# Second layer of a two-layer transformer: one PSUM bank a batch, probabilities scaled by a diagonal product, ten contexts ahead

## What was changed

`f_ps` becomes three banks, one a batch, and holds x3, the attended values, the bias and the linear part one after the other; x4 is read from it and is no longer stored. VectorE's product and sum of `attended` goes. The 1/sum of the softmax is put on a diagonal (ScalarE, two 128x128 activations a batch) that multiplies the probabilities as they are transposed, a matmul in place of a transpose. The bias comes in by a matmul of a row of ones, twice a batch, in place of ScalarE's copy. Keys and transposed context share a bank, and the transposition of context n + 1 now comes after the values of n. Ten contexts instead of seven are made ahead of the cycles; the order of the cycles' lists changes on all engines and they reach one cycle further. The loads of the accumulator are issued further ahead.

```diff
-        g_bank = ps("c_g_ps", [P, 512])
-        g_ps = g_bank[:, 0:KC * CTX].rearrange("p (k c) -> p k c", k=KC)
+        g_ps = ctxT_bank[:, 256:256 + KC * CTX].rearrange("p (k c) -> p k c", k=KC)
-        o_ps = ps("c_o_ps", T2)
-        f_ps = ps("c_f_ps", T2)
+        f_ps = [ps(f"c_f_ps{i}", T2) for i in range(RING)]
-        CYCLES = range(-3, B + 3)
-        EARLY = 7
+        CYCLES = range(-4, B + 4)
+        EARLY = 10
...
             for n in range(RING):
                 load_x2(n)
+            for n in range(CTX_RING, CTX_RING + 4):
+                load_context(n)
             for s, value in past["added"]:
                 sp.wait_ge(s, value)
             for n in range(RING):
                 load_acc(n)
-            for n in range(CTX_RING, B):
+            for n in range(CTX_RING + 4, B):
                 load_context(n)
...
             for c in CYCLES:                       # gpsimd
-                scale_back(c - 2)
-                inverse_std(N4, c - 1, s_xn4)
-                inverse_std(N3, c + 1, s_xn3)
+                inverse_std(NA, c + 3, s_x3)
+                inverse_std(N3, c + 2, s_xn3)
                 to_blocks(c - 1)
-                inverse_std(NA, c + 3, s_x3)
+                inverse_std(N4, c, s_xn4)
+                scale_back(c - 1)
...
-            def attended(n):
-                dve.reciprocal(rs[i][:], psum_[i][:]).then_inc(s_rs, 1)
-                for u in range(2):
-                    j = dve.scalar_tensor_tensor(out=x4[i][:, u, :], in0=o_ps[:, u, :],
-                                                 scalar=rs[i][:, u:u + 1], in1=x3[n % RING][:, u, :],
-                                                 op0=ALU.mult, op1=ALU.add)
+            def inverse_sums(n):
+                dve.wait_ge(s_e, n + 1)
+                ge(dve, s_dg, n - 1)
+                dve.reciprocal(rs[n % 2][:], psum_[n % 2][:]).then_inc(s_rs, 1)
...
             for c in CYCLES:                       # vector
                 bounded(c)
-                stats_acc(c + 3)
                 residual(c + 2)
+                inverse_sums(c)
+                stats_x3(c + 2)
+                centre(c + 3)
                 scales(c - 1)
-                stats_x3(c + 2)
-                attended(c)
+                stats_acc(c + 4)
                 stats_x4(c)
-                centre(c + 3)
...
+            def diagonals(n):
+                act.wait_ge(s_rs, n + 1)
+                ge(act, s_pT_p, n - 1)
+                for u in range(2):
+                    j = act.activation(dg[n % 2][:, u, :], ident[:], ACT.Identity,
+                                       scale=rs[n % 2][:, u:u + 1])
+                j.then_inc(s_dg, 1)
-            def lay_bias(n):
-                act.copy(f_ps[:], fb[:].unsqueeze(1).broadcast_to(T2)).then_inc(s_fb, 1)
             for n in range(EARLY):                 # scalar
-                keep_context(n + 1)
                 keep_keys(n)
                 keep_values(n)
+                keep_context(n + 1)
             for c in CYCLES:
-                n = c + EARLY
-                exps(c)
-                normalise_x4(c - 1)
-                if late(n + 2):
-                    keep_keys(n + 2)
-                keep_probsT(c)
-                normalise_x3(c + 1)
-                keep_result(c - 2)
-                lay_bias(c - 1)
-                if late(n + 3) and n + 3 > EARLY:
-                    keep_context(n + 3)
-                round_blocks(c - 1)
-                keep_xnT(c + 1)
-                if late(n + 1):
-                    keep_values(n + 1)
-                keep_xdT(c - 1)
+                exps(c - 1)
+                normalise_x4(c - 2)
+                diagonals(c - 1)
+                keep_result(c - 4)
+                keep_probsT(c - 1)
+                keep_xdT(c - 3)
+                keep_xnT(c)
+                normalise_x3(c + 1)
+                round_blocks(c - 2)
+                n = c + 11
+                if late(n):
+                    keep_keys(n)
+                    keep_values(n)
+                    if n + 1 < B:
+                        keep_context(n + 1)
...
             def start_result(n):
-                pe.wait_ge(s_x4, n + 1)
-                pe.wait_ge(s_fb, n + 2)
+                pe.wait_ge(s_x3, n + 1)
+                ge(pe, s_o, n - 2)
-                pe.matmul(f_ps[:].rearrange("p u d -> p (u d)"), ident[:], x4[n % 2], start=False, ...)
+                pe.matmul(f_ps[n % RING][:].rearrange("p u d -> p (u d)"), ident[:], x3[n % RING], start=True, ...)
             def linear(n):
                 for u in range(2):
+                    pe.matmul(f_ps[n % RING][:, u, :], ones[0:1, :], fb[0:1, :],
+                              start=False, stop=False, skip_group_check=True)
                     for k in range(KC):
...
             def turn_context(n):
-                ge(pe, s_ctxT, n)
+                ge(pe, s_g, n)
             def keys(n):
-                ge(pe, s_g, n)
             def turn_probs(n):
-                pe.wait_ge(s_e, n + 1)
+                pe.wait_ge(s_dg, n + 1)
-                    j = pe.transpose(pT_ps[:, u, :], pr[n % 2][:, u, :], ident[:])
+                    j = pe.matmul(pT_ps[:, u, :], pr[n % 2][:, u, :], dg[n % 2][:, u, :],
+                                  start=True, stop=True)
             def weigh(n):
-                ge(pe, s_x4, n)
-                    j = pe.matmul(o_ps[:, u, :], pT[n % 2][0:CTX, u, :], vv[n][0:CTX, :],
-                                  start=True, stop=True)
+                    j = pe.matmul(f_ps[n % RING][:, u, :], pT[n % 2][0:CTX, u, :], vv[n][0:CTX, :],
+                                  start=False, stop=True, skip_group_check=True)
...
             for n in range(EARLY):                 # tensor
-                turn_context(n + 1)
                 keys(n)
                 values(n)
+                turn_context(n + 1)
...
             for c in CYCLES:
-                n = c + EARLY
-                turn_probs(c)
-                linear(c - 2)
-                weigh(c)
-                turn_rows(c + 1)
-                if late(n + 4) and n + 4 > EARLY:
-                    turn_context(n + 4)
-                start_result(c - 1)
-                scores(c + 1)
-                turn_quantised(c - 1)
-                if late(n + 3):
-                    keys(n + 3)
-                if late(n + 2):
-                    values(n + 2)
+                turn_quantised(c - 3)
+                turn_probs(c - 1)
+                start_result(c - 1)
+                weigh(c - 1)
+                scores(c)
+                linear(c - 3)
+                turn_rows(c + 1)
+                n = c + 11
+                if late(n):
+                    keys(n)
+                    values(n)
+                    if n + 1 < B:
+                        turn_context(n + 1)
```

More of the change, by code:

```diff
@@ L1827, in second_phase @@
         pT = ring("c_probsT", [P, 2, P], n=2)
-        x4, xn4 = ring("c_x4_", T2, n=2), ring("c_xn4_", T2, n=2)
+        xn4, dg = ring("c_xn4_", T2, n=2), ring("c_diagonal", [P, 2, P], n=2)
         am, sc, rsc = (ring("c_amax", [P, 2 * NB], n=2), ring("c_scale", [P, 2 * NB], n=2),
@@ L1834, in second_phase @@
         tie = sb("c_tie", [P, 1])
+        ones = sb("c_ones", [P, P])
         class Norm:
@@ L1896, in second_phase @@
         s_pT = sem("c_probsT_ready")
-        s_o_p = sem("c_attn_psum")
+        s_o_p = sem("c_x4_psum")
         s_rs = sem("c_rs_ready")
-        s_x4 = sem("c_x4_ready")
+        s_dg = sem("c_diagonal_ready")
         s_xn4 = sem("c_xn4_ready")
-        s_fb = sem("c_result_bias_set")
         s_am = sem("c_amax_ready")
@@ L1966, in sync @@
                 load_acc(n)
-            for n in range(CTX_RING, B):
+            for n in range(CTX_RING + 4, B):
                 load_context(n)
-            for c in CYCLES:
+            for c in range(-5, B + 4):
                 if exists(c - 2):
@@ L1972, in sync @@
                     sp.dma_start(rows(out, c - 2), o[c % 2][:]).then_inc(s_ost[c % 2], 16)
-                if exists(c + 5) and c + 5 >= RING:
-                    load_acc(c + 5)
+                if RING <= c + 5 < B:
                     load_x2(c + 5)
+                if RING <= c + 8 < B:
+                    load_acc(c + 8)
             for i in range(2):
@@ L2018, in gpsimd @@
             pool.memset(tie[:], TIE * FP8_DOWN).then_inc(s_tie, 1)
+            pool.memset(ones[:], 1.0).then_inc(s_tie, 1)
             for c in CYCLES:
-                scale_back(c - 2)
-                inverse_std(N4, c - 1, s_xn4)
-                inverse_std(N3, c + 1, s_xn3)
+                inverse_std(NA, c + 3, s_x3)
+                inverse_std(N3, c + 2, s_xn3)
                 to_blocks(c - 1)
-                inverse_std(NA, c + 3, s_x3)
+                inverse_std(N4, c, s_xn4)
+                scale_back(c - 1)
         def vector(dve):
@@ L2056, in residual @@
                 dve.wait_ge(s_x2_in[n % RING], loaded(n))
```

(70 more changed lines are left out.)

## What the kernel has to compute

```python
def _L1_xattn_ref(q, k, v, mask, Wq, Wk, Wv):      # q = layernorm(x), k = v = ctx, 120 rows a batch
    Q = jnp.einsum('bse,ed->bsd', q, Wq)
    K = jnp.einsum('bse,ed->bsd', k, Wk)
    V = jnp.einsum('bse,ed->bsd', v, Wv)
    Z = jnp.einsum('bqd,bkd->bqk', Q, K) * scale
    Z = jnp.where(mask == 0, -1000000000.0, Z)
    score = jax.nn.softmax(Z, axis=-1)
    return jnp.einsum('bqk,bkd->bqd', score, V)

def _L1_ffn_ref(x, weight, bias):                  # x = layernorm(x)
    xq, xs = _mx_quantize(x2)                      # blocks of 32: max |x| / 7.5, rounded to an fp6 grid
    wq, ws = _mx_quantize(w2)
    xd = (xq * xs[..., None]).reshape(x2.shape)
    wd = (wq * ws[..., None]).reshape(w2.shape)
    return xd @ wd.T + bias                        # the residual x is not added here

x = x + _L1_xattn_ref(_layernorm(x), ctx_1024, ctx_1024, mask, Wq, Wk, Wv)
x = x + _L1_ffn_ref(_layernorm(x), weight, bias)
```

## Baseline

| | us |
|---|---|
| median of 3 runs | 998.87 (998.56 to 1007.27) |
| profiled execution, its time | 997.94 |
| its span | 996.2 |
| PE busy | 935.4 (94%) |
| DVE busy | 529.5 (53%) |
| ACT busy | 517.4 (52%) |
| POOL busy | 491.4 (49%) |

### Profiler output for the unedited kernel

The page is one execution under the profiler, slowest core; times in us unless marked ns, Lnnn a source line. Parts: engine busy times, 40 slices in busy tenths (PEclk is TensorE's granted clock), DMA queues, the critical chain, the costliest instruction groups (busy, mean ns, idle before and its releaser), DMA issues. The chain is left out here.

```text
span 996.2 us, 22054 instructions
## 1 busy us (share of the span) xinstructions
PE 935.4 (94%) x7133; PEld 798.8 (80%) x7133; DVE 529.5 (53%) x1300; ACT 517.4 (52%) x1310; POOL 491.4 (49%) x659
## 2 busy tenths in 40 slices
PE   6999999899989959999999999999999999899785
PEld 4777777677758949999999999999999998677563
DVE  3787898788874514453223232322323233899972
ACT  4877777677764713433433333333333333587774
POOL 2444344565663176754343444353444432477763
PEclk9999999999999978999999999999999999999999
DMA  6234453344433454533222222122221216423301
GB/s 185 82 117 147 131 178 117 116 143 145 149 118 107 115 123 68 65 44 50 46 47 39 43 39 34 32 37 39 33 43 33 44 28 176 152 78 112 99 33 43
DMA packets 86127, 85.39 MB, mean 86 GB/s; under 512 B 19296, under 2 KB 81184, under 8 KB 85888
## 3 DMA queue, kind: packets, MB, share of 16 engines
q1 hardware_dynamic: 70336, 65.28, 21.6%
q0 software_dynamic: 15680, 18.69, 12.2%
HBM read 52.54 MB, written 31.39 MB: 84 GB/s over the span
## 5 line engine op out<-in xcount | busy, mean ns | idle before, releaser
L1751 ACT ACTIVATE b_hiddenT<-b_H,b_b 128x128 f32<-128x128 f32 x568 | 161.4, 369 | 336.0 <-PE b_H L1581 288.6
L1581 PEld LDWEIGHTS b_H<-b_rowsT,b_w 128*128 128x128 f32 x2272 | 267.6, 193 | 16.5 <-issue 12.9
L1581 PE MATMUL b_H<-b_rowsT,b_w 128*128 128x128 f32 x2272 | 270.1, 276 | 10.3 <-issue 9.9
L1602 PE MATMUL b_Y<-w_sb,b_hiddenT 128*128 x1136 | 259.0, 381 | 1.1 <-issue 1.1
L1602 PEld LDWEIGHTS b_Y<-w_sb,b_hiddenT 128*128 128x128 f32 x1136 | 211.9, 191 | 27.7 <-issue 1.4
L1519 POOL DMA_INDIRECT ffn_rows<-b_y,b_slots x71 | 140.6, 1981 | 185.8 <-DVE b_y L1686 117.0
L1682 DVE TENSOR_TENSOR b_y<-b_Y,b_b 128x256 f32<-128x256 f32 x71 | 30.1, 424 | 314.2 <-PE b_Y L1602 231.2
L1508 POOL DMA_INDIRECT b_rows<-xn_rows,b_slots x71 | 72.9, 1026 | 73.6 <-PE b_xT L1570 53.3
L1669 DVE COPY b_w<-w_sb 128x2048 f32 x71 | 87.7, 1235 | 36.2 <-issue 32.3
L1243 ACT COPY a_probsT<-a_T 120x512 f32<-120x512 f32 x128 | 74.7, 584 | 47.7 <-PE a_T L939 39.4
L423 POOL DMA_INDIRECT buckets<-r_pay,r_place x64 | 67.3, 1051 | 47.8 <-DVE r_pay L373 26.9
(11 more groups left out here) (232 smaller groups left out, 1289.9 us busy)
## 6 DMA issues: line engine op xcount, KB each, us to landing
w_sb<-in_L_ffn_W SPq DMA_DIRECT2D x32, 512.0 KB
x_rows<-a_x SPq DMA_DIRECT2D x32, 128.0 KB
xn_rows<-a_xn SPq DMA_DIRECT2D x32, 128.0 KB
shared_rows<-a_shared SPq DMA_DIRECT2D x32, 128.0 KB
b_spare<-shared_rows SPq DMA_DIRECT2D x16, 256.0 KB
ffn_rows<-b_spare SPq DMA_DIRECT2D x16, 256.0 KB
c_x<-x_rows SPq DMA_DIRECT2D x16, 256.0 KB, 3.1
c_acc<-ffn_rows SPq DMA_DIRECT2D x16, 256.0 KB, 2.9
```

The lines of the kernel that those rows point to most:

```text
L1581: j = pe.matmul(H_ps[i][:, c * P:(c + 1) * P], w1c[i][:, k * HID + c * P:k * HID + (c + 1) * P], xT[:, k * P:(k + 1) * P], start=(k == 0), ...
L1602: j = pe.matmul(y_ps[i][:, 0:D], hT[i][:, c * P:(c + 1) * P], w2_sb[:, bass.ds(e * (HB * D) + c * D, D)], start=(c == 0), stop=(c == HB - 1))
L1751: j = act.activation(hT[i][:, c * P:(c + 1) * P], H_ps[i][:, c * P:(c + 1) * P], ACT.Gelu, bias=b1c[i][:, c:c + 1])
```

## Expected

No engine was full; a ring through the engines was taken to set the 7.72 us cycle, falling to about 7.3. Terms 9 + 15 - 5 gave 19 us more; the forecast was 1017 us, range 1002 to 1029.

## Timing with the edit

The kernel now needs 2.6% more time.

| | before | after |
|---|---|---|
| median of 10 runs, us | 998.71 (991.58 to 1009.28) | 1024.35 (1017.54 to 1032.89) |
| ratio, 95% interval | | 1.0256 (1.0208 to 1.0303) |
| profiled execution | 997.94, span 996.2 | 1028.61, span 1026.9 |

A forecast was written before the change was run, and what follows sets the result against it.

The forecast's parts named there:

- The contexts ahead of the cycles: Before the cycles: keys wait for turn and copy, about 2.75 us a context instead of 1.96; first rows about 9 us late.
- The contexts inside the cycles: Six contexts: ScalarE's copies wait for TensorE's whole cycle and hold back the next exponentials; 15 us more in all.
- The cycles without contexts: About eleven steady cycles, 7.72 us each before: each about 0.4 us shorter, giving back 4 to 5 us.
- the round: Steady cycle: the ring through the engines, without the linear part and both copies but with the diagonals, about 7.3 us.
- TensorE's own work: Steady cycle: TensorE close behind the ring at about 7 us, since the bias products add half of 1.89.
- The tail behind the last weighing: End of the kernel, behind the cycles: stays as it is.
- The other side: Early contexts more hidden, steady cycle 7 us or less: saves 10 us or more, ending near 990; over 1% faster given 0.09.

## Looking back

### Why the prediction was right

The prediction was 1017 us with a range of 1002 to 1029; 1024.35 was measured, 25.6 us more than before where 18 were forecast (its terms, 9 + 15 - 5, add up to 19). The direction and its reason hold. One term was too small, and another came out right by luck.

Three marks of TensorE's timeline are used below: the first context transposed, the first rows turned (the first batch's input, transposed for its scores), and the weighings (probabilities times values, one a batch, sixteen in all).

**The main cause** is where the change puts the work on contexts. With the contexts ahead of the cycles turned one ahead again, and those inside the cycles moved right behind the scores, the last weighing comes 23.8 us earlier, out of the 26.4 us by which the change had made it later, and the kernel takes 1011.5 us against 1005.9 before. Nearly all of what is left stands behind the last weighing, where this kernel takes 22.3 us instead of 17.0, at half clock.

**The contexts ahead of the cycles, forecast +9 us: measured +8.95.** It was said that each takes 2.75 us instead of 1.96, since its keys now wait for the turn and a copy of the same context. It took 2.74, and the first rows were turned 29.3 us after the first context instead of 20.35. Turning them one ahead again, in a bank of their own, brought 7.0 of it back at that point, and 6.3 us in the time from the first context to the end; the other 2 us at that point are left with ten contexts instead of seven. The wait comes from the order, in which a context is turned only behind the values of the one before. That this order follows from the bank that keys and turned context now share is read from the code, and no run takes the two apart. The Trainium skill, PSUM — Partial Sum Buffer, "PSUM bank collisions raise a hardware error", says that two engines in the same partitions of one bank at once raise an error, and that the hardware does not make one of them wait. No run here shows what happens without such an order.

**The contexts inside the cycles, forecast +15 us: measured +21.7.** This is the step that was mis-sized. It was put at 3 us ahead of the first weighing and 12 us over the next four intervals, because ScalarE's copies of a context wait for TensorE's whole cycle and the next exponentials for the copies. From the first rows to the first weighing the change adds 6.4 us, and 15.3 over the four intervals. The order was read rightly: ScalarE waited 6.05 us for TensorE before its copies and the next exponentials, and with the contexts moved ahead of the linear part the two longest intervals fell from 13.6 and 13.1 us to 9.25 and 9.05. What was left out is TensorE's clock. In the changed kernel TensorE waits 1.7 to 2.8 us for the diagonals in each of five cycles, and behind the wait it works at the lower of its two levels, 1.2 GHz: the granted clock was 0.50 inside the first weighing, and two products that take 1.02 and 1.03 us in other cycles take up to 1.9 each. The Trainium skill, TensorE: Matmul & The Clock Gate, Part 1, says that a gate sets the array's clock by how busy the engine has recently been, at 1.2 or at 2.4 GHz. The trace agrees: the granted clock is 0.50 and 1.00 in the two levels, and the low one came behind idle time in all five cycles. Filling the wait with useless products kept the clock at 1.00 and brought the last weighing 8.0 us forward, 6.7 of them up to the fifth: with the clock full this term is 15.0 us. That it then meets the forecast's 15 is partly luck, as 5.7 us of it fall ahead of the first weighing, where 3 were expected and two contexts stand in the way, and 9.3 on the four intervals, where 12 were.

**The cycles without contexts, forecast -4 to -5 us: measured -4.2** over the eleven intervals, by luck. Two lengths were forecast: 7.3 us for the round from the scores through the softmax, the diagonals and the weighing back to the scores, and about 7 us for TensorE's own work, the bias in it at 0.94 us (half a linear part). The longer of the two was to set the cycle. The cycle did fall from 7.72 to 7.29 us, but TensorE has no gap in it, so its own work is what sets it. With the two bias products of a batch left out the cycle was 6.97 us with waits in it, so the round is no longer than that. The bias as a product costs TensorE 1.6 us a batch and the cycle 0.32 of it. Which part of the change shortened the round (the three banks, the lost copies, the new order of the lists) no run takes apart. The first of the eleven intervals is 0.6 us longer than before, since the weighing that it starts with is at the low clock; the other ten give 4.8 us back.

**The tail behind the last weighing, forecast unchanged: +0.4 us** (17.5 against 17.0). It did not stay so in the variants: it took 22 to 23 us in three of them, with a granted clock of 0.50.

**The other side**, that early contexts are hidden and the cycle falls to 7 us or less, failed at both ends: the first rows were later by all that was forecast, and TensorE had been given 1.6 us of bias in a cycle that without it was 6.97.

### What to carry to other kernels

When an engine's list gets a block of extra work in some cycles, ask what the other engines' lists have to wait for behind it: work at the end of TensorE's cycle, with its copies ahead of ScalarE's next exponentials, turned 2 us of work into about 6 us of cycle (4.5 with the clock kept full), and the same block two places earlier cost 2. When two buffers move into one PSUM bank, look at what order of the work they then need: here a context was turned only behind the values of the one before, and that cost 0.78 us for each of ten contexts. When a change makes TensorE wait in every cycle, allow for what may follow at half clock (8 us here), and look at the granted clock of the stretch behind a gap before blaming the products themselves.

### What the runs showed of the hardware

A wait of TensorE of 1.7 to 2.8 us in a cycle of 10 to 13 us was followed by 3 to 4 us at half clock five times in the changed kernel. The gap alone does not decide it. In the kernel without bias products the first of those weighings took 1.03 us, the second and third 1.91, the fourth 1.03 again. With all contexts early a wait of 2.39 us was followed by products of 1.02 and 1.03 us. A wait of 2.3 us ahead of the second weighing was followed by a weighing of 1.91 us where only the block was moved, and of 1.03 us where the early contexts were turned one ahead as well.

Nor are long gaps needed: in the tails of three kernels the clock fell to 0.50 and stayed there to the end, which cost 5 us each time, in the one with filler behind gaps of 0.38 and 0.68 us, with TensorE busy for 1.94 of 3 us there. The changed kernel has the same gaps in its tail (0.39 and 0.68 us) and kept 1.00 nearly to its end. What tells the two apart is open, and no run was made for it; each of these is one profile of one execution.

A product with one row of ones, 1x256 f32, took 0.31 us an instruction from start to start, two for each half batch. That is no less than the full 128x256 ones beside it (0.24 to 0.27), and these took 0.22 in the kernel without the bias products: the single row saves nothing.
